# Router norms of the first attention: roots on VectorE from a bit seed, norms on ScalarE, and the second choice of each quad half a pair later

## The edit

In the first mixture only, the root leaves GpSimd. VectorE computes it in ten small operations on 128x4 tiles (`root`): variance plus epsilon, a seed from the bits of the number, two refinements, and the product of mean and root as a bias. ScalarE writes the four normed tiles of a quad (`norms_r_a`) for quads 0 to 6; quad 7 keeps VectorE's norms. VectorE's last four steps of `second` move from the end of a pair to the start of the next, interleaved with the root; `placed` moves from the first half of a pair to the second, `lead` follows it, and TensorE's `counts` stands behind the scores of the pair's second half. GpSimd runs its 64 scatters with no roots between them.

```diff
@@ -48,7 +48,10 @@
 LEAD, SECOND, PLACED = 5, 8, 5
 LIMITS, GATES = 7, 14
 START = 3
-DISPATCHED = 7
+
+
+ROOT = 10
+SEED = 1597463007.0
 
 
 def need(eng, sem, value):
@@ -125,6 +128,7 @@
         xr = sb("xr", [P, NT, XR])
 
         st = sb("st", [P, 4, 6]); mv = sb("mv", [P, NT, 2]); ve = sb("ve", [P, NT]); rstd = sb("rstd", [P, NT])
+        rt = sb("rt", [P, 5, 4])
         st2 = sb("st2", [P, 4, 6]); mv2 = sb("mv2", [P, 4, 2]); ve2 = sb("ve2", [P, 4]); rstd2 = sb("rstd2", [P, 4])
         nb = sb("nb", [P, 4]); nb2 = sb("nb2", [P, 4]); nm = sb("nm", [P, 4]); nm2 = sb("nm2", [P, 4])
         xn = sb("xn", [P, 4, D])
...
@@ -551,16 +556,17 @@
                 need(pool, S.xn2_ready, PAIRS + i)
                 pool.tensor_scalar(nm2[:, :], mv2[:, :, 0], -1.0, 1.0, ALU.mult, ALU.mult).then_inc(S.ln2_nm, 1)
                 pool.wait_ge(S.ln2_nm, i + 1)
-                pool.wait_ge(S.ln2_rstd, PAIRS + i + 1)
+                pool.wait_ge(S.ln2_rstd, i + 1)
                 pool.tensor_tensor(nb2[:, :], nm2[:, :], rstd2[:, :], ALU.mult).then_inc(S.ln2_nb, 1)
 
             def rstd2_of(n):
+
                 pool.wait_ge(S.ln2_mv, n)
                 if n > PAIRS + 1:
 
                     pool.wait_ge(S.xn2_ready, n - 1)
                 pool.tensor_scalar(ve2[:, :], mv2[:, :, 1], EPS, 1.0, ALU.add, ALU.mult).then_inc(S.ln2_ve, 1)
-                pool.wait_ge(S.ln2_ve, n)
+                pool.wait_ge(S.ln2_ve, n - PAIRS)
                 pool.tensor_tensor(rstd2[:, :], ve2[:, :], neg_half[:, :], ALU.pow).then_inc(S.ln2_rstd, 1)
 
             def dispatch(l, k):
@@ -608,17 +614,8 @@
                 query_masks()
                 for q in range(2, 7):
                     rstd_of(q, q + 1)
-                rstd2_of(1)
                 rstd_of(7, 8)
-                rstd2_of(2)
-                done = 0
-                for i in range(2, PAIRS):
-                    upto = 4 + DISPATCHED * (i - 2)
-                    for k in range(done, upto):
-                        dispatch(0, k)
-                    done = upto
-                    rstd2_of(i + 1)
-                for k in range(done, 2 * NT):
+                for k in range(2 * NT):
                     dispatch(0, k)
 
             def attn_b_consts():
@@ -803,8 +800,6 @@
                     a_scores(n + 1)
                 if 0 <= n + 2 < SEQS:
                     a_project(n + 2)
-                if valid(i - 2):
-                    counts(i - 2, KK_)
                 if valid(i):
                     a_values(n)
                 if 0 <= n + 3 < SEQS:
@@ -816,6 +811,8 @@
                     a_probs_transpose(n + 1)
                 if 0 <= n + 2 < SEQS:
                     a_scores(n + 2)
+                if valid(i - 2):
+                    counts(i - 2, KK_)
                 if valid(i - 1):
                     r_logits(i - 1)
                 if 0 <= n + 3 < SEQS:
@@ -1187,6 +1184,14 @@
                 act.wait_ge(S.lead, LEAD * n + 2)
                 act.activation(G[:, 4 * q:4 * q + 4, :], S_[:, :, :], ACT.Exp).then_inc(S.exped, 1)
 
+            def norms_r_a(n):
+
+                act.wait_ge(S.root, ROOT * (n + 1))
+                for j in range(4):
+                    a = act.activation(xr[:, 4 * n + j, 0:D], x[:, 4 * n + j, :], ACT.Identity, bias=nb2[:, j:j + 1],
+                                       scale=rstd2[:, j:j + 1])
+                a.then_inc(S.xn2_ready, 1)
+
             def attn_a_pair(i):
                 n = 2 * i
                 if valid(i):
@@ -1199,6 +1204,8 @@
                     v_copy(n + 2)
                 if 0 <= n + 3 < SEQS:
                     xnT_copy(n + 3)
+                if valid(i - 1):
+                    norms_r_a(i - 1)
 
                 if valid(i - 1):
                     r_copy(i - 1)
@@ -1402,10 +1409,10 @@
                 if j == 3:
                     a.then_inc(S.xn_ready, 1)
 
-            def stats2(q, half):
-                for j in (2 * half, 2 * half + 1):
+            def stats2(q, first, upto):
+                for j in range(first, upto):
                     a = dve.bn_stats(st2[:, j, :], x[:, 4 * q + j, :])
-                if half == 1:
+                if upto == 4:
                     a.then_inc(S.ln2_stats, 1)
 
             def stats2_end(n):
@@ -1417,6 +1424,38 @@
                     a = dve.bn_aggr(mv2[:, j, :], st2[:, j, :])
                 a.then_inc(S.ln2_mv, 1)
 
+            def root(n, k):
+
+                v, y, t, z, y1 = ve2[:, :], rt[:, 0, :], rt[:, 1, :], rt[:, 2, :], rt[:, 3, :]
+                if k == 0:
+                    dve.wait_ge(S.ln2_mv, n + 1)
+                    dve.tensor_scalar(v, mv2[:, :, 1], EPS, None, ALU.add).then_inc(S.root, 1)
+                    return
+                dve.wait_ge(S.root, ROOT * n + k)
+                if k == 1:
+                    dve.tensor_scalar(y.bitcast(I32), v.bitcast(I32), -0.5, SEED, ALU.mult, ALU.add).then_inc(S.root, 1)
+                elif k == 2:
+                    dve.tensor_tensor(t, y, y, ALU.mult).then_inc(S.root, 1)
+                elif k == 3:
+                    dve.tensor_tensor(z, t, v, ALU.mult).then_inc(S.root, 1)
+                elif k == 4:
+
+                    dve.scalar_tensor_tensor(out=t, in0=z, scalar=-10.0 / 3, in1=z, op0=ALU.add, op1=ALU.mult).then_inc(S.root, 1)
+                elif k == 5:
+                    dve.scalar_tensor_tensor(out=y1, in0=t, scalar=5.0, in1=y, op0=ALU.add, op1=ALU.mult).then_inc(S.root, 1)
+                elif k == 6:
+
+                    dve.scalar_tensor_tensor(out=t, in0=y1, scalar=-27.0 / 1024, in1=y1, op0=ALU.mult, op1=ALU.mult).then_inc(S.root, 1)
+                elif k == 7:
+                    dve.tensor_tensor(z, t, v, ALU.mult).then_inc(S.root, 1)
+                elif k == 8:
+
+                    need(dve, S.xn2_ready, n)
+                    dve.scalar_tensor_tensor(out=rstd2[:, :], in0=z, scalar=9.0 / 16, in1=y1, op0=ALU.add, op1=ALU.mult).then_inc(S.root, 1)
+                else:
+                    dve.scalar_tensor_tensor(out=nb2[:, :], in0=mv2[:, :, 0], scalar=-1.0, in1=rstd2[:, :],
+                                             op0=ALU.mult, op1=ALU.mult).then_inc(S.root, 1)
+
             def norm_r(n, j):
                 t = 4 * (n % PAIRS) + j
                 if j == 0:
@@ -1425,7 +1464,10 @@
                         dve.wait_ge(S.slots1, 512)
                         dve.wait_ge(S.slots2_even, 256)
                         dve.wait_ge(S.slots2_odd, 256)
-                    dve.wait_ge(S.ln2_rstd, n + 1)
+                    if n < PAIRS:
+                        dve.wait_ge(S.root, ROOT * (n + 1))
+                    else:
+                        dve.wait_ge(S.ln2_rstd, n + 1 - PAIRS)
                 a = dve.tensor_scalar(xr[:, t, 0:D], x[:, t, :], mv2[:, j, 0:1], rstd2[:, j:j + 1], ALU.subtract, ALU.mult)
                 if j == 3:
                     a.then_inc(S.xn2_ready, 1)
@@ -1621,13 +1663,18 @@
                 routed, led = valid(i - 2), valid(i - 1)
                 if valid(i):
                     inverse_sums(n)
+                if led:
+                    root(i - 1, 2)
                 if 0 <= n + 1 < SEQS:
                     maxes(n + 1)
-                for j in range(PLACED):
+                for j in range(4):
+                    if led:
+                        root(i - 1, 3 + j)
                     if routed:
-                        placed(i - 2, j, bank[2])
-                    if led and j < 4:
-                        norm_r(i - 1, j)
+                        second(i - 2, 4 + j)
+                if led:
+                    for k in range(7, ROOT):
+                        root(i - 1, k)
                 if i == 0:
                     stats(4, 5)
                 if valid(i):
@@ -1646,23 +1693,20 @@
                     if i == -1:
                         dve.wait_ge(S.x_tail, 16)
                     stats(4 * i + 6, 4 * i + 7)
-                for j in range(LEAD):
-                    if led:
-                        lead(i - 1, j)
+                for j in range(PLACED):
+                    if routed:
+                        placed(i - 2, j, bank[2])
                     if valid(i + 2) and i > -2 and j < 4:
                         if j == 0:
                             need(dve, S.xn_tr, 2 * i + 4)
                         norm(i + 2, i + 3, j)
                 if i == -1:
                     stats(3, 4)
-                if led:
-                    second(i - 1, 0)
-                    second(i - 1, 1)
-                if valid(i):
-                    stats2(i, 0)
-                if led:
-                    second(i - 1, 2)
-                    second(i - 1, 3)
+                for j in range(LEAD):
+                    if led:
+                        lead(i - 1, j)
+                    if valid(i) and j < 2:
+                        stats2(i, j, j + 1)
                 if i == PAIRS - 2:
                     split_sw1()
                 if i == PAIRS - 1:
```

(26 more changed lines are left out.)

## The program it belongs to

```python
def _layernorm(x, axis=-1, eps=1e-05):
    m = jnp.mean(x, axis=axis, keepdims=True)
    v = jnp.var(x, axis=axis, keepdims=True)
    return (x - m) / jnp.sqrt(v + eps)
...
    logits = x @ router_w                      # x is the normed input of the mixture
    gates = jax.nn.softmax(logits, axis=-1)
    idx1 = jnp.argmax(gates, axis=-1)
    idx2 = jnp.argmax(gates * (1.0 - mask1), axis=-1)
    pos1 = jnp.cumsum(mask1, axis=0) - mask1
    pos2 = jnp.cumsum(mask2, axis=0) - mask2 + jnp.sum(mask1, axis=0, keepdims=True)
    # a token's slot in its expert is its place in these counts
    expert_in = jnp.einsum('nec,nh->ech', dispatch, x)
    y = sum of the two chosen experts' outputs, weighted
    shared = jax.nn.silu(x @ sw1 + sb1) @ sw2 + sb2
    out = y + 0.1 * shared
...
    x = x + attn_a(layernorm(x))
    x = x + ffn(layernorm(x))
    x = x + attn_b(layernorm(x))
    x = x + ffn(layernorm(x))
```

## The kernel as it stood

| what | value |
|---|---|
| median of 3 runs | 800.91 us (799.04 to 801.18) |
| the profiled execution | 797.76 us, span 796.0 us, mean clock 0.97 |
| TensorE (PE) busy | 718.9 us, 90% of the span |
| VectorE (DVE) busy | 498.9 us, 63% |
| ScalarE (ACT) busy | 444.4 us, 56% |
| GpSimd (POOL) busy | 442.7 us, 56% |

### Its profile

One profiled execution on the slowest core, in us unless ns is written; L12 is line 12 of the kernel. 1 busy time (PEld: TensorE's weight loads), 2 busy tenths in 40 slices (PEclk: granted clock), 3 DMA queues, 4 the chain that ended last, 5 costly groups with the idle time before them and its releaser, 6 DMA issues. The chain is left out here.

```text
span 796.0 us, 18381 instructions
## 1 busy us (share of the span) xinstructions
PE 718.9 (90%) x6280; PEld 655.4 (82%) x6280; DVE 498.9 (63%) x1594; ACT 444.4 (56%) x1135; POOL 442.7 (56%) x564
## 2 busy tenths in 40 slices
PE   5888789899999998799999899999987799999994
PEld 4777689799999997677777777777787799999994
DVE  4877765245444447678888989877764355444438
ACT  2554444344444442687887878877654244444456
POOL 6367777155555562154455777776775155555530
PEclk9999969899999999899999999999999799999999
DMA  7996111233333223434433443333011233343138
GB/s 253 321 288 164 43 47 53 75 99 99 98 99 123 77 78 102 138 99 123 126 87 112 136 139 91 104 115 103 23 50 46 77 92 102 97 119 105 51 107 229
DMA packets 82723, 89.34 MB, mean 112 GB/s; under 512 B 13016, under 2 KB 70970, under 8 KB 82536
## 3 DMA queue, kind: packets, MB, share of 16 engines
q1 hardware_dynamic: 72432, 70.56, 29.8%
q0 software_dynamic: 9216, 17.34, 6.5%
q10 hardware_dynamic: 984, 0.29, 0.2%
HBM read 49.63 MB, written 39.67 MB: 112 GB/s over the span
## 5 line engine op out<-in xcount | busy, mean ns | idle before, releaser
L1233 ACT ACTIVATE hT<-bank,bias_T 128x256 f32<-128x256 f32 x448 | 175.5, 475 | 213.1 <-PE bank L877 213.0
L596 POOL DMA_INDIRECT y_rows<-yo,row_cur x160 | 157.7, 985 | 146.6 <-DVE yo L1740 119.8
L898 PE MATMUL bank<-w_s,hT 128*128 128x128 f32 x1280 | 155.9, 275 | 0.0
L1828 DVE TENSOR_REDUCE negp<-bank 128x2 f32<-128x512 f32 (+1 forms) x192 | 129.4, 685 | 42.4 <-PE bank L946 25.1
L581 POOL DMA_INDIRECT x_slots<-xr,slot_u x128 | 130.2, 1017 | 40.6 <-issue 34.0
L898 PEld LDWEIGHTS bank<-w_s,hT 128*128 128x128 f32 x1280 | 150.0, 192 | 0.0
L877 PE MATMUL bank<-xT_hl,w_hl 128*128 128x256 f32 x960 | 136.3, 292 | 3.4 <-DVE w_hl L1713 2.6
L645 POOL TENSOR_SCALAR_AFFINE_SELECT pt<-pt 128x512 f32<-128x512 f32 x128 | 86.2, 679 | 89.9 <-ACT pt L1294 89.5
L1294 ACT ACTIVATE pt<-bank 128x512 f32<-128x512 f32 x192 | 107.7, 596 | 36.8 <-PE bank L967 35.3
L1740 DVE TENSOR_TENSOR yo<-bank,b_b 128x256 f32<-128x256 f32 x80 | 34.0, 425 | 146.5 <-PE bank L898 146.5
L877 PEld LDWEIGHTS bank<-xT_hl,w_hl 128*128 128x128 f32 x960 | 121.5, 193 | 4.2 <-DVE w_hl L1713 3.0
(11 more groups left out here) (209 smaller groups left out, 1203.4 us busy)
## 6 DMA issues: line engine op xcount, KB each, us to landing
xg<-x_slots SPq DMA_DIRECT2D x80, 136.0 KB, 2.2
w_s<-in_L_ffn_w SPq DMA_DIRECT2D x32, 256.0 KB, 3.1
qk_rows<-qks SPq DMA_DIRECT2D x16, 512.0 KB, 3.8
bdk<-qk_rows SPq DMA_DIRECT2D x192, 32.0 KB
qc<-qk_rows SPq DMA_DIRECT2D x48, 128.0 KB, 2.9
x_slots<-xg SPq DMA_DIRECT2D x1, 5440.0 KB, 21.4
y_rows<-xg SPq DMA_DIRECT2D x1, 4096.0 KB, 15.2
yab<-y_rows SPq DMA_DIRECT2D x16, 256.0 KB, 3.3
```

The lines of the kernel that those rows point to most:

```text
L596: pool.indirect_dma_start(y_rows, bass.IndirectOffsetOnAxis(ap=row_cur[:, g % ROWS, j:j + 1], axis=0), yo[:, g % RING, j, :], None, bounds ...
L898: m = pe.matmul(yb(w, l)[:, j * P:(j + 1) * P], hT[:, w % 2, f, j * P:(j + 1) * P], wt[:, f, :], start=(f == 0), stop=(f == FT - 1))
L1233: a = act.activation(hT[:, w % 2, f, :], HB[2 * (w % 2) + f // 2][:, (f % 2) * 256:(f % 2) * 256 + 256], ACT.Silu, bias=bias_T[:, b0 + f:b ...
L1828: dve.tensor_reduce(dst, AB[(g + k) % 2][:, :].rearrange("p (j k) -> p j k", j=heads), AX.X, ALU.max, negate=True).then_inc(S.amax_done, 1)
```

## On the chip

The edit cost 1.9% of the run time.

| what | before | after |
|---|---|---|
| median | 800.94 us (798.75 to 801.57) | 814.79 us (812.6 to 819.93) |
| ratio to before, 95% interval | | 1.0187 [1.0165, 1.0208] |
| span of the profiled execution | 796.0 us | 816.3 us |
| mean granted clock | 0.97 | 0.948 |

The change costs 13.9 us, clear of the noise by the interval of the ratio. The profiled execution after lies above the median of its kernel: it is 16.4 us behind before's at the head of the expert chunks, and 4 us more behind at the end, most of it lost in attention B, which the change doesn't touch.

A forecast was written before the change was run, and what follows sets the result against it. A loop of waits, with no engine full, was taken to set attention A's period. Pairs +4.2 us and the last root about +0.5 us, less 5.5 us at the seam, gave about -0.8 us: 800.0 us, range 794 to 808 us.

The forecast's parts named there:

- Root on VectorE: Attention A, from aggregation to router's transposes: VectorE's root steps and maxima estimated to end at about 2.8 us.
- ScalarE's four norms of a quad: Attention A, behind the root: each norm half as wide as the 0.39 us copy, four taking 0.8 to 1.5 us.
- VectorE's second half of a pair: Attention A: about 0.2 us shorter, since the wait for the exponentials of the gates is filled.
- The period of a pair: Attention A, 10.75 us between router's transposes, set by a loop of waits: net +0.6 us a pair, +4.2 us over seven.
- The clock: TensorE before router's transposes: no clock cost in the sum; if it falls in some pairs, 10 us more, 810 us.
- What makes the long wait: Attention A: TensorE's two waits in a pair merge into one of over 2 us before the router's transposes.
- The seam: From attention A's pieces to expert chunks: scatters end near 137, ahead of pieces near 146.5; the whole 5.5 us lost goes.
- The rival: Raised in the experiments, no chance given: ScalarE's norms explain the loss by length alone; VectorE's norms then give 810 us.

The follow-up runs named there:

- the move alone: Kernel before with only counts, slots and the second choice's last four steps half a pair later, roots on GpSimd, norms on VectorE: 801.84 us, ratio 1.0013.

## Afterwards

### Why the prediction was wrong

The time was forecast at 800.0 us in a range of 794 to 808 us, hardly a change; it is 814.8 us. The main cause is the clock of TensorE. The chain of VectorE's root and ScalarE's norms makes TensorE wait 2.3 us or more for the router's rows in each pair of attention A, and after each such wait its clock falls from 2.4 to 1.2 GHz for some microseconds, so that the granted clock of the first six pairs behind a wait is 0.75 to 0.87. With 9 useless matmuls put into each wait, and nothing else altered, the granted clock between 40 and 100 us goes from 0.80-0.86 to 1.00, and the time from 814.8 to 801.5 us: 13.3 us, against a loss of 13.9 us. Not all of the 13.3 us is a loss that the change made: the stretch between the last two router transposes ran at a clock of 0.50 in the kernel before too and took 11.66 us, and with the 9 matmuls it ran at 0.97 and took 10.16 us. The Trainium skill, page "TensorE: Matmul & The Clock Gate", section "HAM oscillation — how this bites in real kernels", describes this form of loss, a loop in which a wait throttles the engine again in every turn and each turn starts cold; this trace agrees, with a lower clock behind each of these waits and 13.73 us a pair, against 11.61 us when the wait is filled.

Point by point:

- **Root on VectorE, forecast to end 2.8 us after the aggregation.** It ends after 2.57 us. This step held.
- **ScalarE's four norms of a quad, forecast at 0.8 to 1.5 us.** This term was too small: they take 1.66 us. The price was halved from a 128x256 copy of 0.39 us, since a norm is half as wide. But one norm takes 0.50 us (0.48 to 0.52), longer than the copy of twice its width; what a copy lacks is a bias and a scale read from a tile for every row, and no run here takes these two apart. From the end of the aggregation to the router's transposes it is then 4.5 us, and not about 3.7 us; before, it was 2.96 us. The Trainium skill, page "ScalarE: Activation LUTs", section "What ACT_TABLE_LOAD costs", gives 186 ns + 0.833 ns an element for an activation with immediate scale and bias, and some 93 ns more for each of them that is a pointer. An estimate by that page is 186 + 107 + 186 = 479 ns for a norm, and the trace agrees with 477 to 519 ns.
- **VectorE's second half of a pair, forecast 0.2 us shorter.** With the clock held it is 0.7 us shorter: from the router's transposes to the end of the next aggregation it takes 7.10 us (59.09 to 66.19), against 7.79 us before (53.04 to 60.83).
- **The period of a pair, set by the loop of waits, forecast at +0.6 us.** With the clock held it is 11.61 - 10.75 = +0.86 us. That this came out close is partly luck: the chain ahead of the transposes grew by 1.5 us and not by 0.8 us, and the other stretch shrank by 0.7 us and not by 0.2 us.
- **The clock, forecast to stay.** This is the step that failed: its cost was put at nothing in the sum. A wait of over 2 us with a fall of the clock was named as the way to a slower kernel, priced at 10 us for a time of 810 us, which lay outside the stated range. The clock falls in every pair, and costs 13.73 - 11.61 = 2.12 us in each of the four pairs measured. Without this loss the sum was near: with the 9 extra matmuls the kernel takes 801.5 us, and 800.0 us was forecast.
- **What makes the long wait.** It was put down to two waits that merge, because the counts move behind the scores. The merge alone isn't enough: with the move alone six of the seven waits are 0.64 to 1.95 us, the clock is 1.00 between 40 and 100 us and the kernel takes 801.8 us. Nor is it needed: with root and ScalarE's norms alone, the counts in their old place, the waits are 2.21 to 2.44 us and the kernel takes 815.5 us. It is the longer chain ahead of the rows that brings the wait over 2 us in every pair.
- **The seam, forecast to give 5.5 us back.** It gives 4.7 us: the wait of 2.57 us for the first chunk is gone, and the third chunk begins 5.10 us behind the last piece, not 9.84 us; the forecast took 4.3 us for a start without a wait. GpSimd's last scatter ends at 153.8 us, 9 us ahead of the pieces' end. The mechanism held, and it doesn't hang on the pairs' being late: with VectorE's norms and 7 extra matmuls a pair, TensorE starts the first chunk at 143.85 us without a wait, and the last scatter ends at 134.85 us. With the move alone and roots still on GpSimd, the last scatter ends at 139.98 us, and TensorE, there at 138.74 us, waits 4.94 us.

The rival, that ScalarE's norms cost by their own length, is worth about 3 us: with the clock held in both, the kernel with ScalarE's norms takes 801.5 us and 11.61 us a pair, and the one with VectorE's norms 798.5 us and 11.00 us a pair. Against the 10.75 us of before that leaves 0.25 us a pair for the rest of the change. With VectorE's norms and no extra matmuls the changed kernel takes 801.2 us, in spite of a clock that fell in three of four pairs of its trace. That trace is of an execution of 805.1 us, slower than most of this kernel, so how much of its 2.7 us against 798.5 us is clock isn't shown. Why a wait of 2.1 to 2.5 us is followed by a low clock in some pairs and not in others stays open.

### What to carry to other kernels

When a change makes a wait of TensorE longer, price the clock and not only the wait: look in the trace for waits of the new length and at what the matmuls behind them took. Here 0.5 us more in a chain, ScalarE's norms in place of VectorE's, cost 13.6 us over seven turns, of which some 3 us is its own length. Don't take one length of wait as safe or unsafe: here waits of 2.1 to 2.5 us went both ways. Price a ScalarE operation by its operands as well as its width, and where a loop of waits can't be shortened, a few useless matmuls ahead of the wait, ending before the data come, can give back the clock: 9 of them in each wait gave back 13.3 us, and 16, which ended after the data had come, only 5.3 us.

### What was not expected of the hardware

- The length of the wait alone didn't decide whether the clock fell. In the changed kernel each of the waits of 2.34 to 2.76 us was followed by a fall. With VectorE's norms, waits of 1.64, 1.71 and 1.76 us left the clock at its upper level, and waits of 1.96, 2.14 and 2.25 us were followed by a fall. But a wait of 1.95 us, with the move alone, was followed by a pair at 1.00, and so was one of 2.21 us, with root and ScalarE's norms in the old order; behind one of 2.47 us, with the move alone, the clock was 1.00 for 8 us more.
- A clock that falls for part of a pair can't be seen in the busy share: PE was busy for 81% of the stretch from 60 to 80 us before (16.29 us) and after (16.22 us), with a granted clock of 1.00 and of 0.80.
- A norm on ScalarE of 128x128, with bias and scale read from tiles, takes 0.50 us, and VectorE's of the same size 0.34 us.
